# Expert stage of a mixture-of-experts kernel: 192 whole blocks and 16 mixed blocks in place of 224 whole ones

**Profile.** How to read it: one execution, slowest core, us unless ns; L and a number is a source line. 1 busy time by engine, 2 the same in 40 slices (tenths; PEclk the granted TensorE clock), 3 DMA queues, 4 the chain that set the end, 5 groups by cost and what they waited for, 6 DMA issues and landing times.

```text
span 1514.0 us, 50415 instructions
## 1 busy us (share of the span) xinstructions
PE 1311.2 (87%) x10768; PEld 1150.5 (76%) x10769; DVE 1092.3 (72%) x5484; ACT 745.8 (49%) x2296; POOL 921.6 (61%) x981
## 2 busy tenths in 40 slices
PE   6877772799999999789989998952999999999986
PEld 5766661699999999678766766742999999999765
DVE  6676654478888888576368888863788888888576
ACT  3433320466666666300356666721666666666100
POOL 3777777466666666422017776775566666666687
PEclk9776775899999999899699999955999999999998
DMA  9963333465556555397003333444565556564698
GB/s 316 404 248 130 126 130 127 146 184 184 186 185 190 181 187 178 119 330 256 1 29 136 142 131 131 147 174 144 176 188 187 184 183 186 180 184 139 231 315 280
DMA packets 155771, 275.35 MB, mean 182 GB/s; under 512 B 28966, under 2 KB 108091, under 8 KB 155712
## 3 DMA queue, kind: packets, MB, share of 16 engines
q1 hardware_dynamic: 115776, 161.32, 34.6%
q0 software_dynamic: 39936, 113.33, 20.2%
HBM read 147.64 MB, written 135.27 MB: 187 GB/s over the span
## 4 chain that ended last, share of the span: by engine, by line
PE 30%; DVE 7%; DMA 5%; issue 4%; POOL 3%; ACT 1%; DVEq 0%; SPq 0%; POOLq 0%; ACTq 0%
PE ps L711 26%; DMA ans<-answers 4%; PE ps L831 3%; POOL dispatch_rows L656 2%; DVE smax L1926 1%; DVE yb L1846 1%; POOL xres L693 1%; DVE stats L1469 0%; DVE prob L1936 0%; DVE rstd L1456 0%; DVE newt L1454 0%; DVE newt L1455 0%; PE ps L719 0%; DMA blk<-normed_transposed 0%; POOL answers L672 0%
## 5 line engine op out<-in xcount | busy, mean ns | idle before, releaser
L711 PE MATMUL ps<-xbt,ans 128*128 128x128 f32 x3584 | 477.0, 276 | 0.3 <-ACT ans L1274 0.3
L711 PEld LDWEIGHTS ps<-xbt,ans 128*128 128x128 f32 x3584 | 439.0, 193 | 0.9 <-ACT ans L1274 0.8
L672 POOL DMA_INDIRECT answers<-yb,didx x224 | 220.2, 983 | 160.9 <-issue 118.0
L672 POOL DMA_INDIRECT answers<-ans,didx x224 | 220.1, 983 | 122.2 <-issue 120.2
L1703 DVE SCALAR_TENSOR_TENSOR picked<-iota_e,etab,blk 128x32 f32<-128x32 f32 x896 | 190.7, 250 | 119.9 <-DVE yb L1724 40.1
L656 POOL DMA_INDIRECT dispatch_rows<-blk,idx x192 | 188.4, 981 | 142.9 <-issue 129.3
L1274 ACT COPY ans<-wgu 128x512 f32 x448 | 274.6, 613 | 0.2 <-issue 0.2
L711 PE MATMUL ps<-wdn,hb 128*128 x896 | 267.6, 381 | 1.3 <-DVE ans L1724 1.3
L632 POOL DMA_INDIRECT dispatch_rows<-blk,idx x192 | 187.3, 976 | 79.0 <-issue 57.2
L1280 ACT ACTIVATE sg<-ps 128x128 f32<-128x128 f32 x448 | 124.4, 278 | 218.5 <-PE ps L711 216.8
L831 PE MATMUL ps<-ident,blk 128*128 128x128 f32 x896 | 172.9, 275 | 33.6 <-DMA blk<-dispatch_rows 33.6
(11 more groups left out here) (230 smaller groups left out, 1996.7 us busy)
## 6 DMA issues: line engine op xcount, KB each, us to landing
blk<-dispatch_rows SPq DMA_DIRECT2D x448, 160.0 KB
ans<-answers SPq DMA_DIRECT2D x54, 512.0 KB, 4.9
ans<-answers SPq DMA_DIRECT2D x54, 256.0 KB, 4.8
wgu<-in_gate_up SPq DMA_DIRECT2D x32, 256.0 KB
dispatch_rows<-blk,idx POOLq DMA_INDIRECT x384, 2.5
dispatch_rows<-padt SPq DMA_DIRECT2D x32, 160.0 KB
yb<-answers SPq DMA_DIRECT2D x10, 512.0 KB, 4.8
wdn<-in_down SPq DMA_DIRECT2D x16, 256.0 KB
```

The lines of the kernel that those rows point to most:

```text
L672: pool.indirect_dma_start(out=answers_dram, out_offset=bass.IndirectOffsetOnAxis(ap=didx[:, q:q + 1], axis=0), in_=block_answers(q), in_of ...
L711: return nc.tensor.matmul(out_, lhs, rhs, start=start, stop=stop)
```

**Timings so far.**

| what | value |
|---|---|
| runs | 1511.94, 1512.52, 1519.0 us; median 1512.52 |
| profiled execution | span 1514.0 us, 50415 instructions; this span is its own time |
| TensorE busy | 1311.2 us (87%), granted clock 0.909 in the mean |
| VectorE, ScalarE, POOL busy | 1092.3 (72%), 745.8 (49%), 921.6 us (61%) |
| costliest group | gate and up matmuls at L711: 3584 records, 477.0 us |
| expert stages | about 272 to 632 and 1049 to 1410 us of the span |

**Reference program.**

```python
logits = xf @ gate_weight.T                      # 4096 x 32 experts
scores = sigmoid(logits); sfc = scores + bias
topk_idx = top_k(masked by the best 4 of 8 groups, 6)
tw = scores at topk_idx, normed to a sum of 2.5
for each expert e with weights gu (256 x 256), dn (256 x 128):
    g, u = xf @ gu[:128].T, xf @ gu[128:].T
    routed += combine[:, e] * (silu(g) * u @ dn.T)
out = routed + shared_expert(xf)
```

**Modification.** Blocks 0 to 191 are whole blocks as before. The 16 blocks 192 to 207 are mixed: partitions 0 to 63 hold up to 64 rows of one expert, partitions 64 to 127 up to 64 rows of another. The threshold for a whole block moves by 64 rows (an expert's rest of up to 64 rows goes into a half, a longer rest takes a whole block), and whole blocks beyond the 192nd are split into two halves. There are 208 blocks in place of 224, in each of the two stages.

In a mixed block gate and up are computed the other way round: the rows are stationary (64 columns of xbt per half) and 256 columns of weights move, the lower half's straight from wgu, the upper half's from staged. So the hidden values come out with rows on partitions, and a transpose on TensorE (mixed_turn) with a copy by ScalarE (turn) is added ahead of the down matmuls, of which there are two, one per half; the upper half's down weights are loaded from DRAM by an extra DMA (load_down). SP loads the two halves with two DMAs; all of SP's table reads go one load ahead, and those of the mixed blocks are made during the last 16 whole loads. v_table grows. The code of mixed blocks is written out, not looped. The counting semaphore take, for which nobody waits, becomes one for all stages.

The diff, cut to its core:

```diff
-NB = 224
+WHOLE = T * TOPK // P
+MIXED = E // 2
+NB = WHOLE + MIXED
...
-            iota(iota_thr[:], [[P, E]], 0, 0)
+            iota(iota_thr[:], [[P, E]], SEG, 0)
... sp_experts
+            def load(n, q, m=None):
+                at_ = row_of(first[q % 2])
+                if m is None or n + 1 < WHOLE:
+                    fetch(first[1 - q % 2], n + 1)
+                freed(n)
+                sp.dma_start(block_rows(q), rows_dram[bass.ds(at_, P), :]).then_inc(s.ld[q], 16)
+            def load_mixed(m):
+                n = WHOLE + m
+                freed(n)
+                for k in range(2):
+                    reg = ahead[(2 * m + k) % 16]
+                    sp.dma_start(block_rows(n % LOADS)[k * SEG:(k + 1) * SEG, :],
+                                 rows_dram[bass.ds(row_of(reg), SEG), :]).then_inc(s.ld[n % LOADS], 16)
+                    if m + 8 < MIXED:
+                        fetch(reg, WHOLE + 2 * (m + 8) + k)
+            def load_down(m):
+                n = WHOLE + m
+                sp.reg_load(upper, itab[0:1, bass.ds(WHOLE + 2 * m + 1, 1)])
+                if m >= 4:
+                    sp.wait_ge(s.d, n - 3)
+                e = sp.snap(upper, min_val=0, max_val=E - 1)
+                sp.dma_start(upper_down(n % 4), wdn_in[:, bass.ds(e * D, D)]).then_inc(s.dn[n % 4], 16)
...
+            for k, n in enumerate(range(WHOLE - 4 * LOADS, WHOLE)):
+                load(n, n % LOADS, m=0)
+                fetch(ahead[k], WHOLE + k)
+            for m in range(4):
+                load_down(m)
+            for m in range(MIXED + 4):
+                if m < MIXED:
+                    load_mixed(m)
+                if m >= 8:
+                    load_down(m - 4)
... pe_experts
+            def mixed_gate_up(n):
+                j = n % 2
+                e = pe.snap(lower[n % 3], min_val=0, max_val=E - 1)
+                pe.wait_ge(s.staged, n + 1)
+                pe.wait_ge(s.xt, n + 1)
+                for c in range(KC):
+                    for half, weights in enumerate((wgu[:, c, bass.ds(e * (2 * I), 2 * I)], staged[:, j, c, :])):
+                        g = mm(ps[half * SEG:(half + 1) * SEG, GU + n % 4, 0:2 * I],
+                               xbt[:, j, c * P + half * SEG:c * P + (half + 1) * SEG],
+                               weights, start=(c == 0), stop=(c == KC - 1))
+                g.then_inc(s.gu, 1)
+            def mixed_turn(n):
+                pe.wait_ge(s.h, n + 1)
+                pe.transpose(ps[:, GU + n % 4, D:D + P], hb[:, n % 2, :], ident[:]).then_inc(s.th, 1)
+            def mixed_down(n):
+                e = pe.snap(lower[n % 3], min_val=0, max_val=E - 1)
+                pe.wait_ge(s.ht, n - WHOLE + 1)
+                pe.wait_ge(s.dn[n % 4], s.downs_by_now + 16 * ((n - WHOLE) // 4 + 1))
+                pe.wait_ge(s.y, n - 1)
+                for half, weights in enumerate((wdn[:, bass.ds(e * D, D)], upper_down(n % 4))):
+                    g = mm(ps[half * SEG:(half + 1) * SEG, DN + n % 2, 0:D],
+                           turned_hidden(n % 2)[:, half * SEG:(half + 1) * SEG], weights)
+                g.then_inc(s.d, 1)
... order in a mixed step n: gate and up of n, turn of n - 1, down of n - 2, transposes of n + 2
... act_experts
+            def turn(n):
+                act.wait_ge(s.th, n - WHOLE + 1)
+                act.copy(turned_hidden(n % 2), ps[:, GU + n % 4, D:D + P]).then_inc(s.ht, 1)
... order in a mixed step n: SiLU of n, staging of n + 2, turn of n - 1, row copy of n + 2
... pool_experts: unchanged, over 208 blocks
... v_table: 19 more small instructions, and 8 (halves_of_partitions) in the first stage alone
```

More of the change, by code:

```diff
@@ new lines, in sp_experts @@
+            upper = sp.alloc_register(f"upper_{s.n}")
+            def load_down(m):
[5 more added lines that the diff above has]
+                sp.dma_start(upper_down(n % 4), wdn_in[:, bass.ds(e * D, D)]).then_inc(s.dn[n % 4], 16)
+            fetch(first[0], 0)
+            for n in range(LOADS):
+                load(n, n, m=0)
@@ L822, in pe_experts @@
             expert = [pe.alloc_register(f"expert{j}_{s.n}") for j in range(2)]
+            lower = [pe.alloc_register(f"lower_expert{j}_{s.n}") for j in range(3)]
             pe.wait_ge(s.tab, 1)
@@ L1282, in step @@
                     stage(n + 2, j)
+                if m is not None and WHOLE <= n - 1:
+                    turn(n - 1)
+                if m is None or n + 2 < NB:
                     xt_copy(n + 2, j)
-                if m is None or n + 3 < NB:
+                if m is not None and WHOLE <= n + 3 < NB:
+                    act.reg_load(expert[1 - j], itab[0:1, bass.ds(2 * (n + 3) - WHOLE + 1, 1)])
+                elif m is None or n + 3 < NB:
                     act.reg_load(expert[1 - j], itab[0:1, bass.ds(n + 3, 1)])
@@ new lines, in v_table @@
+            mixed, left, at_, whole, off = (tcol[:, 8 + k:9 + k] for k in range(5))
+            st.then(v.tensor_scalar(left, cum[:, E - 1:E], -float(WHOLE), 0.0, ALU.add, ALU.max))
+            st.then(v.scalar_tensor_tensor(out=left, in0=left, scalar=-2.0, in1=half_of[:, 0:1], op0=ALU.mult, op1=ALU.add))
+            st.did(v.tensor_scalar(mixed, left, 0.0, None, ALU.is_ge))
+            st.then(v.tensor_tensor(over, over, cum, ALU.subtract))
+            st.then(v.scalar_tensor_tensor(out=which, in0=over, scalar=mixed, in1=cum, op0=ALU.mult, op1=ALU.add))
@@ L1658, in v_table @@
-                lcol = tcol[:, 8 + h:9 + h]
-                st.then(v.tensor_scalar(ge, cum, iota_blk[:, h:h + 1], None, ALU.is_le))
+                ecol, scol, fcol = (tcol[:, k:k + 1] for k in range(3))
+                lcol, tcol_ = tcol[:, 3:4], tcol[:, 4:5]
+                place, ends = (iota_blk[:, 0:1], cum) if h == 0 else (at_, which)
+                st.then(v.tensor_scalar(ge, ends, place, None, ALU.is_le))
                 st.did(v.tensor_reduce(ecol, ge, X_AXIS, ALU.add))
-                st.then(v.tensor_tensor(start, ge, cum, ALU.mult))
+                st.then(v.tensor_tensor(start, ge, ends, ALU.mult))
@@ L1663, in v_table @@
                 st.then(v.tensor_reduce(scol, start, X_AXIS, ALU.max))
-                st.then(v.tensor_tensor(fcol, iota_blk[:, h:h + 1], scol, ALU.subtract))
+                st.then(v.tensor_tensor(fcol, place, scol, ALU.subtract))
+                if h:
+                    st.then(v.scalar_tensor_tensor(out=start, in0=iota_e[:], scalar=ecol, in1=nb,
+                                                   op0=ALU.is_equal, op1=ALU.mult, accum_out=whole))
+                    st.then(v.scalar_tensor_tensor(out=fcol, in0=whole, scalar=mixed, in1=fcol,
+                                                   op0=ALU.mult, op1=ALU.add))
@@ L1736, in v_experts @@
                     step(g * 8 + q, q)
[L1737 to L1738 removed]
+            st.rebase(start + WHOLE - 8 - 2)
+            for n in range(WHOLE - 8, NB + 2):
                 step(n, n % 8, m=0)
```

127 lines of the change are left out of this document (92 added, 35 removed).

**Predicted.** TensorE alone was taken to bound both expert stages. Per stage -46.4 + 30.8 + 2.5 + 0.1 + 0.4 + 0.4 = -12.2, twice -24.4: 1514.0 to 1489.6, median 1.5 lower, 1488.1 us; range 1475 to 1501.

**Effect.** Change in run time: -1.4%.

The changed kernel takes **1493.95 us** (median of 4 runs, 1491.28 to 1495.69), beside 1513.42 us for the kernel before on the same chip (4 runs, 1511.94 to 1519.0): ratio 0.9859, 95% interval 0.9833 to 0.9885, 19.5 us less. The forecast was 1488, with a range of 1475 to 1501. From profiled execution to profiled execution the spans go from 1514.0 to 1489.4, 24.6 less, where the sum said 24.4. That agreement is in part luck, as the split by phase shows; the profiled execution of the changed kernel is also the fastest of its four.

What follows compares the result with a forecast made beforehand.

Steps and rivals of the forecast that it cites:

- the sum: Both expert stages: all terms added, -12.2 us per stage, twice -24.4, against the profiled execution of 1514.0.
- Part 1: Expert stages, ahead of the last five blocks: 30 periods of 1.545 us removed, 46.4 us per stage.
- again five from the end: Sign for the profile after: the gap of 4.13 us between two POOL scatters shows again, five from the stage's end.
- Part 2: TensorE in a mixed block: period 2.2 us (2.0 to 2.4), switches 0.14 each; adds 30.8 us per stage.
- Part 3: Other engines in a mixed block: ScalarE 1.54 us in 2.2, VectorE 1.25, POOL easy; costed at nothing.
- Part 4: SP's queue at the hand-over to mixed blocks: TensorE waits 2.5 us per stage (0 to 5).
- Part 5: Small terms per stage: first load +0.1, last steps 0.4, last scatter's landing 0.4 us; longer table hidden, costing nothing.
- the pace rival: Mixed blocks: latency or SP sets the pace, 2.6 to 2.7 us a block, +12.6, 1501 us; chance 0.10.
- Cheap switches: Mixed blocks: a switch costs 0.09 us and SP runs ahead, -5.6 and -5.0, 1477 us; chance 0.10.
- Serial halves: Gate and up and down of mixed blocks: halves one after another, period 3.5, +36.4, 1525 us; chance 0.04.
- the clock: Mixed blocks: clock falls to 1.2 GHz, each takes 1.63 us more, +46, 1534 us; chance 0.02.

Runs made afterwards that it cites:

- the experiment: Changed kernel with SP's first four load_down calls moved from the hand-over to the stage's head, before the wait for routed rows: 1487.36 us, ratio 0.9829.

**Why the prediction was right, and where it was not.**

- **Part 1, the removed periods**: 1.545 holds (1.546 in the kernel with 208 whole blocks). Its framing failed: "POOL's five late scatters follow at their own pace" took the gap of the earlier trace rows for a property of the stage's end. It comes behind the 219th call and is gone with 208, so the sign "again five from the end" didn't show. Two things follow: the gap's 2.3 us are saved (9.6 to 7.4 from the last block's transposes to the last scatter, with 208 whole blocks), and the last two mixed blocks lie on the path as well (7.4 to 8.3, so +1.0). Together -1.3 a stage.
- **Part 2, the mixed block**: 2.225 measured, 2.20 forecast. The pairs, the 0.217 per slot, and 0.14 per switch (0.09 and 0.05) all came as read from pe_v; an edit gave 0.15, another 1.63 for the block without switches. That 0.09 is emptying and 0.05 a load was argued and is not shown. 14 x 0.025 is +0.35 per stage.
- **Part 3**: in the steady mixed blocks no other engine was late. ScalarE is busy 22.6 of 45 us. TensorE waited for ScalarE or VectorE only singly, at the hand-over and behind the last block (0.6 and 0.5 us in each stage).
- **Part 4, SP**: mechanism and place right, and at the hand-over the size too: 2.6 and 3.1 us by the experiment for 2.5, with waits of 1.9 and 0.26 in the first stage. The second half of the first mixed block was issued at 572.45, 5.3 us after load 191 (567.20), where I had 5.5. The issue of half a block takes 0.47 us where I took 0.33, but that is 0.3 for the two. What the sum lacked is the later step in which TensorE waits for down weights (2.95 and 3.19 us), worth another 0.5 to 0.7. With it the experiment gives 3.5 per stage.
- **Part 5**: the last landing takes 2.12 (`1376.86 2.12 DMA answers<-ans,didx`), not 2.49; 0.4 too much. The second table is done at 1025.4, and SP's first read starts at 1030.9, behind the landing of the last routed rows (1030.7). So it stays hidden, with 5.5 of cover.
- **The stage's sum** was -12.2 and came out at -13.2 and -12.8: -46.4, +31.2 for the mixed periods, +3.5 for the stall and the late step, and -1.3 at the tail give -13.0. That it fits so well is in part luck: part 4 was 1.0 too low, the tail's -1.3 wasn't forecast, and the 0.9 of part 5 has no place in this account (of it only the landing's 0.4 was looked at).
- **What failed outright** is what isn't in the sum at all: the last DRAIN of POOL. The prediction has no term for the changed number of scatters; it moved the end by 6.3 us (106.2 to 112.6). Less these the median would be near 1488, the forecast. The kernel with 16 extra calls shows that this time can be had.
- **Rivals**: the pace rival with its 2.6 is out for the kernel as it is. But in the last mixed blocks it is nearly a tie: SP issues their loads 2.21 us apart, without a pause (597.49, 599.70, 601.91), beside TensorE's 2.225. SP becomes the bound at once when switches go, which is what its "for" named. Cheap switches: out, 0.15. Serial halves and the clock: out, pairs 0.01 apart and clock 1.00.

**What to carry to other kernels.**

Matmuls with 64 stationary columns for the two halves of the output run as pairs, so that two half-filled blocks cost 2.2 us where one whole block costs 1.55; pay attention to the switches (0.14 to 0.15 us each), and to the queue that must issue twice the loads. When a step is made cheaper, look who issues its loads: here SP took back nearly all that fewer switches gave. And read the last microseconds of the span: an engine may hold the end with work that no busy table shows, and its size may depend on a mere number of calls. When you test such a thing with extra calls, compare with a kernel that has the same additions without the effect.

**What was not expected of the hardware.**

- POOL pauses for about 3 us behind the 17th, 113th and 219th scatter of a stage (scatters 3.4 to 4.2 us apart instead of 1.3 to 1.5); in the two kernels with extra calls that reach so far it came behind the 218th. The last DRAIN takes 1.69 to 9.53 us, 0.08 for each scatter since the last pause. Scatters that write nothing count as well, if they stand among the real ones.
- Calls without effect made a kernel faster: by 9 to 10 us between medians (1492.9 and 1493.95 to 1483.7), of which 6.5 lie in the second stage and the end phase; the kernel with 14 such calls ahead of the stage, which leave the DRAIN long, took 1490.2.
- One late part can hold up a whole load: in the longest waits for down weights fifteen of 16 parts had landed 1.0 to 1.8 us before the last.
- Two matmul groups of different column halves were paired in both orders of the code that were tried (period 2.225 and 2.231).
- A load of 64 rows is issued by SP in 0.47 us, one of 128 rows in 0.33.
